# 142 slots of two 128-row tiles with experts of their own, instead of 156 slots of one 256-row tile, in a mixture-of-experts kernel

## The diff under test

A tile is now 128 rows, and a slot holds two tiles (n = 0, 1) that may have different pairs of experts. There are 256 + 28 = 284 tiles, so 142 slots. The loops take 4 slots in a round (36 rounds, the last of 2), and both `row_in` and `expert_out` have 4 buffers. SP loads each tile's rows by a transfer of its own. Layer 1 becomes 48 matmuls of 128 columns; layer 2 keeps 48, with a bias matmul for each tile and expert. All weights lie in one tensor, and PE works out the addresses of a group of matmuls in a run of register operations ahead of it; the expert numbers are read once a slot.

```diff
-TILE = 256
-HALVES = TILE // P
+TILE = P
+HALVES = 2
-SLOTS = TOKENS // TILE + NP
-UNROLL = 6
-OUT_SLOTS = 3
+SLOTS = (TOKENS // TILE + NP) // HALVES
+UNROLL = 4
...
-        expert_out = [take(HALVES * C).rearrange("p (a c) -> p a c", a=HALVES) for _ in range(OUT_SLOTS)]
+        expert_out = [take(HALVES * C).rearrange("p (a c) -> p a c", a=HALVES) for _ in range(UNROLL)]
...
-            def tile_rows(i, s):
-                start = sp.value_load(table[0:1, bass.ds(i * ENTRY + (GROUPS + s), 1)], min_val=0, max_val=ROWS - TILE)
-
-                wait(sp, returned[s % OUT_SLOTS], given_back(i - 1, s + OUT_SLOTS))
-                sp.dma_start(row_in[s], rows_dram[bass.ds(start, TILE), :].rearrange("(a p) c -> p a c", p=P)
-                             ).then_inc(row_loaded[s], 16)
+            def slot_rows(i, s):
+                if not (isinstance(i, int) and i == 0):
+                    sp.wait_ge(returned[s], i * (HALVES * 16))
+                for n in range(HALVES):
+                    start = sp.value_load(table[0:1, bass.ds(i * ENTRY + (UNROLL + HALVES * s + n), 1)],
+                                          min_val=0, max_val=ROWS - TILE)
+                    sp.dma_start(row_in[s][:, n, :], rows_dram[bass.ds(start, TILE), :]).then_inc(row_loaded[s], 16)
...
             def turn_tile(i, s):
-
                 slot = s % UNROLL
-                pe.wait_ge(row_loaded[slot], (i + s // UNROLL) * 16 + 16)
+                pe.wait_ge(row_loaded[slot], (i + s // UNROLL) * (HALVES * 16) + HALVES * 16)
...
+            def read_experts(i, s):
+                packed = pe.value_load(table[0:1, bass.ds(i * ENTRY + s, 1)])
+                for n in range(HALVES):
+                    for m in range(2):
+                        pe.reg_alu(chosen[s % 2][n][m], packed, EXPERT_DIGIT[n][m], ALU.arith_shift_left)
+                for n in range(HALVES):
+                    for m in range(2):
+                        pe.reg_alu(chosen[s % 2][n][m], chosen[s % 2][n][m], (E - 1) * EXPERT_BYTES, ALU.bitwise_and)
+
+            def address(expert, block, low, last_first):
+                register = pe.alloc_register()
+                base = WEIGHTS_AT + block * BLOCK_BYTES + low * (EXPERT_BYTES // 2) + (EXPERT_BYTES // 2 - 2) * last_first
+                pe.reg_add(register, expert, base)
+                return register
...
-            def layer1(i, s, offsets):
+            def layer1(i, s):
                 r = s % 2
                 pe.wait_ge(xl_ready, upto(i, s, more=1))
-                for m, off in enumerate(offsets):
+                for m in range(2):
                     wait(pe, gelu_ready, upto(i, s, 2, m - 1))
-                    for c in range(FC):
-                        o = hidden(m, c)
-                        hi, lo = w1[c][:, bass.ds(off, P)], w1[c][:, bass.ds(off + P, P)]
-                        pe.matmul(o, hi, xh[r], start=True, stop=False)
-                        pe.matmul(o, hi, xl[r], start=False, stop=False)
-                        mm = pe.matmul(o, lo, xh[r], start=False, stop=True)
+                    for n in range(HALVES):
+                        at = [[address(chosen[r][n][m], c, low, True) for low in range(2)] for c in range(FC)]
+                        xhn, xln = (a[r][:, n * P:(n + 1) * P] for a in (xh, xl))
+                        for c in range(FC):
+                            o = hidden(m, n, c)
+                            hi, lo = (weight(at[c][low], c, low, True) for low in range(2))
+                            pe.matmul(o, hi, xhn, start=True, stop=False)
+                            pe.matmul(o, hi, xln, start=False, stop=False)
+                            mm = pe.matmul(o, lo, xhn, start=False, stop=True)
                     mm.then_inc(h_ready, 1)
...
-            def layer2(i, s, offsets):
+            def layer2(i, s):
...
+                for m in range(2):
                     pe.wait_ge(split_lo, upto(i, s, 2, m + 1))
-                    for c in range(FC):
-                        hi, lo = w2[c][:, bass.ds(off, C)], w2[c][:, bass.ds(off + C, C)]
-                        for n in range(HALVES):
...
+                    for n in range(HALVES):
+                        at_b2 = address(chosen[r][n][m], B2_BLOCK, 0, False)
+                        at = [[address(chosen[r][n][m], FC + c, low, False) for low in range(2)] for c in range(FC)]
+                        o = result(s, n, m)
+                        pe.matmul(o, ones_hl, weight(at_b2, B2_BLOCK, 0, False), start=m == n == 0, stop=False,
+                                  skip_group_check=True)
+                        for c in range(FC):
...
                             pe.matmul(o, a, hi, start=False, stop=False, skip_group_check=True)
-                            pe.matmul(o, a, lo, start=False, stop=False, skip_group_check=True)
-                            mm = pe.matmul(o, b, hi, start=False, stop=c == FC - 1, skip_group_check=True)
+                            pe.matmul(o, b, hi, start=False, stop=False, skip_group_check=True)
+                            mm = pe.matmul(o, a, lo, start=False, stop=c == FC - 1, skip_group_check=True)
                     mm.then_inc(y_ready, 1)
```

More of the change, by code:

```diff
@@ L50 @@
 ROWS = EMPTY_ROW + TILE
-SLOTS = TOKENS // TILE + NP
-UNROLL = 6
-OUT_SLOTS = 3
+SLOTS = (TOKENS // TILE + NP) // HALVES
+UNROLL = 4
 OUT_BUFS = 4
[L55 to L62, removed]
+ROUNDS = -(-SLOTS // UNROLL)
+TAIL = SLOTS - (ROUNDS - 1) * UNROLL
+COLS = HALVES * UNROLL
+ENTRY = UNROLL + COLS
+assert TOKENS // TILE + NP == SLOTS * HALVES and 0 < TAIL < UNROLL and ROUNDS <= P and ROWS < 2 ** 24
+assert (E * E) ** HALVES <= 2 ** 24
 WA, WB, TOKEN, ROW = C, C + 1, C + 2, C + 4
@@ L66 @@
 EPS_C, EPS_T, EPS_X = 1e-6, 1e-5, 1e-5
+EXPERT_BYTES = 2 * P * 2
+BLOCK_BYTES = E * EXPERT_BYTES
+B2_BLOCK = 2 * FC
+WEIGHTS_AT = 16512
+EXPERT_DIGIT = [[6, 9], [0, 3]]
 MAGIC = float(0x5F3759DF)
@@ L89, in constants @@
         "padshift": row(np.where(sign > 0, 0, 1 - TILE)),
-        "slot": UNROLL * p[:, None] + (GROUP * np.arange(GROUPS)[:, None] + np.arange(-1, GROUP)[None, :]).reshape(1, COLS),
+        "slot": COLS * p[:, None] + np.arange(COLS)[None, :],
         "bin": row(np.arange(NP + 1)),
@@ L94, in constants @@
         "experts": row([a * E + b for a, b in PAIRS] + [1]),
-        "packing": row(P * (E * E) ** (np.arange(COLS) % WINDOW)),
+        "packing": row((E * E) ** (np.arange(COLS) % HALVES)),
         "ownblock": np.where(p[:, None] < NB * HID, p[:, None] // HID == np.arange(NB)[None, :], p[:, None] == NB * HID),
@@ L159, in bass_metaformer_conv_moe, with block_of, part_of @@
         tokens_dram = nc.dram_tensor("expert_out", (TOKENS, C), F32).ap()
+        weights = sb("weights", [P, (B2_BLOCK + 1) * BLOCK_BYTES], mybir.dt.uint8)
+        def block_of(n):
+            return weights[:, n * BLOCK_BYTES:(n + 1) * BLOCK_BYTES].bitcast(F16)
+        w1, w2, b2hl = [block_of(c) for c in range(FC)], [block_of(FC + c) for c in range(FC)], block_of(B2_BLOCK)
+        def part_of(w, low):
+            return w.rearrange("p (e t h) -> p e t h", e=E, t=2)[:, :, low, :]
         residual = sb("residual", [P, IMAGES * HW])
[L164 to L169, removed]
         ones_hl = b2hl[:, C:2 * C]
@@ L239, in bass_metaformer_conv_moe @@
         row_in = [take(HALVES * ROW).rearrange("p (a c) -> p a c", a=HALVES) for _ in range(UNROLL)]
-        expert_out = [take(HALVES * C).rearrange("p (a c) -> p a c", a=HALVES) for _ in range(OUT_SLOTS)]
[L241 to L245, removed]
+        expert_out = [take(HALVES * C).rearrange("p (a c) -> p a c", a=HALVES) for _ in range(UNROLL)]
+        xh = [take(TILE).bitcast(F16) for _ in range(2)]
+        xl = [take(TILE).bitcast(F16) for _ in range(2)]
+        h32 = [take(HALVES * FF) for _ in range(2)]
+        hh = [[take(HALVES * FF // 2).bitcast(F16) for _ in range(2)] for _ in range(2)]
+        hl = [[take(HALVES * FF // 2).bitcast(F16) for _ in range(2)] for _ in range(2)]
         top[0] = 0
@@ L290, in bass_metaformer_conv_moe @@
         y_ready, first_weighted, tile_out = sem("y_ready"), sem("first_weighted"), sem("tile_out")
-        returned = [sem(f"returned{s}") for s in range(OUT_SLOTS)]
+        returned = [sem(f"returned{s}") for s in range(UNROLL)]
         y_loaded = [sem(f"y_loaded{q}") for q in range(OUT_BUFS)]
@@ L314, in hidden_all, with hidden @@
             return banks[:, 2 * m:2 * m + 2, :].rearrange("p b n -> p (b n)")
-        def hidden(m, c):
-            return banks[:, 2 * m + c // 2, (c % 2) * TILE:(c % 2 + 1) * TILE]
+        def hidden(m, n, c):
+            return banks[:, 2 * m + n, c * P:(c + 1) * P]
         def result(s, half, m):
@@ L355, in write_pads @@
                 start = engine.value_load(pad_rows[0:1, n:n + 1], min_val=0, max_val=ROWS - TILE)
[L356 to L362, removed]
+                engine.dma_start(rows_dram[bass.ds(start, TILE), :], pad_tile[:]).then_inc(written, 16)
         @block.sync
@@ L384, in _ @@
```

(112 more changed lines are left out.)

## What the kernel has to compute

```python
x = x + conv(_ln_c(x))                    # a gate per token: 1 -> 8 -> 128 channels, sigmoid
t = to_tokens(x)
xn = _ln_t(_ln_t(t)) * ln_g + ln_b        # per expert
probs = softmax(xt @ Wr + br)             # 8 experts
top_p, top_idx = top_k(probs, 2)
weights = top_p / top_p.sum()
h = gelu(xn @ W1[e] + b1[e])              # 128 -> 512
y = h @ W2[e] + b2[e]                     # 512 -> 128
t = t + sum over the two chosen experts of weights * y
```

## Baseline

| what | value |
|---|---|
| median of 3 runs | 1612.8 us (1611.65 to 1614.02) |
| the profiled execution's own time | 1614.37 us |
| its span in the profile | 1612.7 us |
| PE, DVE, ACT, POOL busy | 82%, 78%, 48%, 45% of the span |
| first stage, 90 to 250 us: PE busy, granted clock | 95.02 of 160 us, 0.61 |
| second stage, 700 to 1400 us: PE busy, granted clock | 698.72 of 700 us, 1.00 |
| second stage, 700 to 1400 us: DVE, ACT, POOL busy | 565.01, 357.04, 331.47 us |
| third stage, 1520 to 1612 us: PE busy, DMA share | 51.70 of 92 us, 0.96 |

### Profiler output for the unedited kernel

The page is one execution under the profiler, slowest core; times in us unless marked ns, Lnnn a source line. Parts: engine busy times, 40 slices in busy tenths (PEclk is TensorE's granted clock), DMA queues, the critical chain, the costliest instruction groups (busy, mean ns, idle before and its releaser), DMA issues.

```text
span 1612.7 us, 47322 instructions
## 1 busy us (share of the span) xinstructions
PE 1324.5 (82%) x13620; PEld 1132.2 (70%) x13621; DVE 1255.3 (78%) x3711; ACT 781.7 (48%) x1542; POOL 727.6 (45%) x653
## 2 busy tenths in 40 slices
PE   2964666676676518999999999999999999999655
PEld 1333444444444317999999999999999999999644
DVE  5379999989989846888888788888788888788543
ACT  1364546556555414555555555555555555555333
POOL 0056565555655652444444444444444444445300
PEclk9975566665665658999999999999999999999876
DMA  6021232323323241111111111111111111110299
GB/s 182 14 92 56 103 106 94 115 100 98 117 99 99 78 123 45 48 43 45 44 44 43 47 44 42 45 46 44 46 43 42 44 42 44 44 35 21 88 389 361
DMA packets 98618, 131.28 MB, mean 81 GB/s; under 512 B 16029, under 2 KB 69429, under 8 KB 98587
## 3 DMA queue, kind: packets, MB, share of 16 engines
q1 hardware_dynamic: 64603, 73.34, 15.0%
q0 software_dynamic: 18608, 35.36, 6.6%
q10 hardware_dynamic: 15376, 22.19, 3.8%
HBM read 59.26 MB, written 58.45 MB: 73 GB/s over the span
## 4 chain that ended last, share of the span: by engine, by line
PE 70%; DVE 14%; issue 5%; DMA 5%; ACT 4%; SPq 1%; DVEq 1%; POOL 0%; POOLq 0%; ACTq 0%
PE banks L547 9%; PE banks L567 9%; PE banks L569 9%; PE banks L568 9%; PE banks L549 9%; PE banks L548 8%; PE banks L504 5%; DMA arena<-expert_out 3%; DVE arena L761 3%; PE banks L518 3%; PE banks L536 2%; PE banks L560 2%; PE banks L493 1%; DVE small L761 1%; DVE bn L828 1%
## 5 line engine op out<-in xcount | busy, mean ns | idle before, releaser
L1158 POOL DMA_INDIRECT expert_out<-arena x312 | 427.0, 1369 | 491.1 <-DVE arena L764 429.2
L569 PE MATMUL banks<-w2hl,arena 128*128 x2496 | 434.3, 219 | 0.0
L567 PE MATMUL banks<-w2hl,arena 128*128 x2496 | 434.3, 219 | 0.0
L568 PE MATMUL banks<-w2hl,arena 128*128 x2496 | 434.2, 219 | 0.0
L761 DVE TENSOR_TENSOR arena<-arena 128x1024 f16<-128x1024 f32 (+2 forms) x352 | 396.5, 1126 | 11.9
L1137 POOL DMA_INDIRECT sorted_rows<-arena,pos x256 | 262.1, 1024 | 286.8 <-issue 157.0
L713 ACT ACTIVATE arena<-banks 128x1024 f32<-128x1024 f32 x312 | 319.5, 1024 | 142.8 <-PE banks L549 142.2
L547 PE MATMUL banks<-arena,w1hl 128*128 128x256 f16 x1248 | 341.6, 274 | 1.7 <-issue 0.3
L549 PE MATMUL banks<-arena,w1hl 128*128 128x256 f16 x1248 | 341.4, 274 | 0.0
L548 PE MATMUL banks<-arena,w1hl 128*128 128x256 f16 x1248 | 341.4, 274 | 0.0
L1079 DVE CAST arena<-arena 128x1024 f16<-128x1024 f32 x312 | 215.7, 691 | 157.7 <-ACT arena L713 157.7
(11 more groups left out here) (136 smaller groups left out, 1855.8 us busy)
## 6 DMA issues: line engine op xcount, KB each, us to landing
arena<-sorted_rows SPq DMA_DIRECT2D x156, 132.0 KB, 2.2
arena<-in_x SPq DMA_DIRECT2D x32, 512.0 KB, 3.7
residual<-arena SPq DMA_DIRECT2D x32, 512.0 KB, 3.0
arena<-expert_out SPq DMA_DIRECT2D x32, 512.0 KB, 7.3
out<-arena ACTq DMA_DIRECT2D x32, 512.0 KB, 6.2
expert_out<-arena POOLq DMA_INDIRECT x312, 2.3
residual<-in_L_ffn_W ACTq DMA_DIRECT2D x8, 512.0 KB, 9.3
sorted_rows<-arena,pos POOLq DMA_INDIRECT x256
```

The lines of the kernel that those rows point to most:

```text
L567: pe.matmul(o, a, hi, start=False, stop=False, skip_group_check=True)
L568: pe.matmul(o, a, lo, start=False, stop=False, skip_group_check=True)
L569: mm = pe.matmul(o, b, hi, start=False, stop=c == FC - 1, skip_group_check=True)
L1158: pool.indirect_dma_start(tokens_dram[:, :], bass.IndirectOffsetOnAxis(ap=row_in[s][:, n, TOKEN:TOKEN + 1].bitcast(U32), axis=0), expert_o ...
```

## Measured

New time over old: 1.2162, so slower.

The changed kernel takes 1962.2 us (median of 4 runs, 1958.2 to 1963.5) against 1613.4 us: the ratio is 1.2162, with a 95% interval of 1.2136 to 1.2188. It is slower by 349 us. One of the four runs of the kernel before was slow, at 2050.6 us; the other three took 1611.7 to 1614.0 us. The forecast was 1930 us, with 1820 to 2070 as its range.

A forecast was written before the change was run, and what follows sets the result against it. The four-buffer ring was to bound the second stage: 71 pairs of slots at 16.5 us make 1170 us where it took 900, so 1885 us in all; 45 us for a slower clock give 1930 us, range 1820 to 2070.

The forecast's parts named there:

- the ring of row buffers: Second stage: with four buffers instead of six, PE waits for rows every second turn, near 5 us; two slots take 16.5 us.
- The size of the way: From the end of layer 2 to rows in place, through return and refill: 10.7 us, against a turn of 5.8 us.
- The turn after a wait: Second stage: part of PE's work after each wait may run at half speed, for which 45 us were added in all.
- the address work should stay hidden: PE's sequencer in the second stage: register work for addresses costs no visible time, since no idle time shows for it now.
- a PE that stays fed: Rival, second stage: buffers return early enough, 14 turns of 5.74 us go, making 1532 us; chance of faster 0.07.
- The gain: Second stage: fourteen slots fewer, at about the same PE time per slot (5.8 us), would save some 80 us.

## Review

### Why the prediction held in its main step, and where it failed

**The main cause** of the 349 us is the ring of row buffers, which the change cut from six to four. A buffer is refilled only after its slot's results have been returned to DRAM, and with four buffers PE needs the refilled rows one turn after layer 2 of that slot has ended. The way from there to rows in place took 9.96 us, a turn (PE's work on one slot) takes 5.8 us, and so PE stood idle in every second turn, for about 3.4 us where the prediction had near 5 us. Two turns make a pair, and there are 71. With six buffers put back the changed kernel took 1617.9 us instead of 1962.2 us; with six buffers, but each load made to wait for the return of the slot four before, it took 1960.5 us; and the kernel before, given only that wait, took 1946.9 us instead of 1613.9 us. The prediction named this ring and this wait as what would decide the time.

**The size of the way.** The prediction put the way from the end of layer 2 to rows in place at 10.7 us. It was 9.96 us in the pair of turns read closely and 10.1 us on average over 68 waits. Loads of half the size landed in 1.8 us instead of 2.2 us, and GpSimd took 1.01 us instead of 1.37 us for each of the two transfers back; the rest of the way came out some 0.4 us longer than it was put. Over 71 pairs the average makes some 40 us less.

**The turn after a wait.** The prediction took 5.8 us for it and added 45 us in all for a slower clock. In the pair read closely it measured 7.2 us (1001.76 to 1008.96 us). After 3.3 us with next to no work PE ran for 2.9 us at a granted clock of 0.50, that is at 1.2 instead of 2.4 GHz, which costs 1.45 us. The Trainium skill ("TensorE: Matmul & The Clock Gate", section "What's actually happening") says that the throttled clock is the default and that activity releases it; this trace agrees, with 0.50 after the idle stretch and 1.00 from 1004.6 us on. Other turns lost more: the one from 786.88 us on had a mean clock of 0.65 over 8.72 us, which costs 3.05 us. Over all turns behind a wait the trace adds up to some 130 us. So this term was put at about a third of what it measured. Its error of some 85 us and that of the way, some 40 us the other way, partly cancel, and that the forecast came out only 32 us low owes something to luck.

**The step that failed: "the address work should stay hidden".** The prediction concluded from a sequencer without visible idle time that its register work would go unseen. It did not. With the ring repaired, the kernel took 1617.9 us and not the 1532 us that the prediction gave for a PE that stays fed. At the head of every turn the sequencer reads the expert numbers: a table read of 0.33 us and eight register operations, 1.1 us in one run, while it is 0.9 us ahead of the array when it starts. The array then stood still for 0.29 us, and for another 0.23 us ahead of layer 1, where the next run of register operations found the lead used up. The kernel before had such a read once for three slots. With the same instructions spread over the turn before in three parts, the kernel took 1531.7 us. In the changed kernel itself, by its trace, the wait for rows covers this: behind a wait the sequencer has had its time, and a gap ahead of the other turn only shortens the wait that follows. That is why the forecast of the time did not suffer from it; no run tried the spread reads with four buffers.

**The gain.** Fourteen slots fewer at 5.8 us a turn were put at some 80 us. With both faults out, six buffers and the reads spread, the kernel is 85 us faster than before (1531.7 against 1616.5 us, measured together). Turns of 102 small matmuls cost what the prediction said, 5.78 us, once PE is fed. So the loss adds up as -85 us for the slots, +86 us for the expert numbers at the head of the turn, and +344 us for the ring, each measured with what follows it in this list left out. That makes 345 us from the 1616.5 us that the kernel before took beside the last of these runs; beside the changed kernel it took 1613.4 us, hence 349 us.

**What stays open:** how much of the loss is idle time and how much the clock after it was not tried by itself. The trace of the changed kernel has 237 us of idle time ahead of row loads, without the first two slots, and some 130 us lost at half clock. That is more than the 344 us of the ring, since the waits also take in gaps at the head of the turns that show with six buffers.

### What to carry to other kernels

When a ring of buffers gets shorter, count in turns of the bottleneck engine how long after a buffer's last use its next contents are needed, and set that against the whole way of release, transfer back, refill and landing: here it cost nothing until the way no longer fitted, and then the difference in every second turn at once (with a buffer's next load waiting for the return of the slot five before 1615.6 us, four before 1960.5 us). Work that follows such a wait can be slower too: here every turn behind one had a part at half clock. PE's sequencer hid register work here only as far as it ran ahead, so a long run of it is better spread in pieces shorter than that lead than placed in one, even where the total is small (1617.9 us with the expert numbers read in one run, 1531.7 us in three parts). And a change with two faults can show its gain nowhere until both are out.

### What the runs showed of the hardware that was not expected

PE's sequencer was 0.9 us ahead of the array when it met 1.1 us of register work, and the array lost 0.52 us by it: 0.29 us at once, and 0.23 us more where the next run of register operations found no lead. Eight register operations of 0.032 us each took 0.7 us from the first to the last (1003.7 to 1004.3 us and the operation itself), far more than the sum of their durations.

GpSimd's mean span for one indirect transfer back went with how busy VectorE was in the second stage: 1.37 us with VectorE busy for 565 of 700 us in the kernel before, 1.01 us with 373 us in the changed one, 1.08 us with 513 us with six buffers, and 1.37 us again with 568 us in the fastest kernel. VectorE's busy time alone does not set it: in the first stage of the kernel before, VectorE was busy for 146 of 160 us, and GpSimd's scatters to DRAM took 1.02 us each there. The Trainium skill ("SBUF — State Buffer", section "Who interferes with whom") says that the two share a pair of ports, and that a VectorE instruction with two inputs in SBUF is in the way of a GpSimd instruction that reads SBUF; these numbers fit that, but no run here separates it from other reasons.
